# One-hots for the destination expansion of a graph attention pass: made by VectorE in one comparison, not by ScalarE in four steps

## What was changed

In pass two VectorE compares the destination numbers of six tiles with each partition's node number at once and writes the bf16 one-hots of the coming half, into `onehot_t` for even halves and `away_t` for odd ones. ScalarE does nothing in this pass. TensorE waits for one-hots once for each half, and SyncE reloads a buffer of destination numbers after the comparison that read it.

```diff
+        def onehots_t(L, p):
+            return away_t if L and p // RING % 2 else onehot_t
...
                         if with_rows:
-                            sp.wait_ge(far[L], v * HALVES + h + 2)
+                            sp.wait_ge((far[0], hot_t[1])[L], v * HALVES + h + 2)
...
             def expand(L, width, w, v, p):
-                pe.wait_ge(hot_t[L], v * PAIRS + p + 2)
+                if L == 0:
+                    pe.wait_ge(hot_t[0], v * PAIRS + p + 2)
+                elif p % RING == 0:
+                    pe.wait_ge(hot_t[1], v * HALVES + p // RING + 2)
...
-                        mm = pe.matmul(px[:, j, 0:width], onehot_t[:, j, :], flat(parts[:, bass.ds(w, 1), a, 0:width]),
+                        mm = pe.matmul(px[:, j, 0:width], onehots_t(L, p)[:, j, :], flat(parts[:, bass.ds(w, 1), a, 0:width]),
...
-            with act.Fori(0, total) as v:
-                w = window_of(act, v)
-                for p in range(PAIRS):
-                    if p % RING == 0:
-                        node_distances(1, w, v, p // RING)
-                    node_onehots(1, v, p)
...
+            def node_onehots(w, v, h):
+                dve.wait_ge(drow_in[1][h % 2], v * (8 * HALVES) + (h // 2) * 16 + 16)
+                dve.tensor_scalar(onehots_t(1, h * RING)[:], drow[:, h % 2], nnode[:, bass.ds(w, 1)], 0.0, ALU.add, ALU.is_equal).then_inc(hot_t[1], 1)
+
+            node_onehots(window_of(dve, 0), 0, 0)
             with dve.Fori(0, total) as v:
-                    t0 = dve.value_load(vtab[0:1, bass.ds(v, 1)], min_val=0, max_val=T - 1)
+                    t0, w, after = dve.value_load(vtab[0:1, bass.ds(v, 1)], min_val=0, max_val=T - 1), window_of(dve, v), window_of(dve, v + 1)
                     for half in range(HALVES):
                         base = v * (HALVES * ZSTEPS) + half * ZSTEPS
+                        if half + 1 < HALVES:
+                            node_onehots(w, v, half + 1)
+                        else:
+                            node_onehots(after, v + 1, 0)
```

## The computation

```python
proj_s = feature @ W_s.T
proj_t = feature @ W_t.T
z = proj_s[src] + proj_t[dst]
z = jnp.where(z >= 0, z, NEG_SLOPE * z)
e = (z @ W_attn.T)[:, 0]
...
alpha = e_exp / denom[src]
agg = jax.ops.segment_sum(feature[src] * alpha[:, None], dst, num_segments=n)
```

## Where the time went without the edit

| | us |
|---|---|
| median of 3 runs | 5014.68 (5006.17 to 5906.27) |
| the profiled execution | 5000.83 |
| its span | 4999.0 |
| PE busy | 2818.3 (56%) |
| DVE busy | 2258.5 (45%) |
| ACT busy | 1325.7 (27%) |
| POOL busy | 2792.8 (56%) |

### One profiled run, no edit

The page is one execution under the profiler, slowest core; times in us unless marked ns, Lnnn a source line. Parts: engine busy times, 40 slices in busy tenths (PEclk is TensorE's granted clock), DMA queues, the critical chain, the costliest instruction groups (busy, mean ns, idle before and its releaser), DMA issues. The chain is left out here.

```text
span 4999.0 us, 58820 instructions
## 1 busy us (share of the span) xinstructions
PE 2818.3 (56%) x11852; PEld 1985.2 (40%) x11853; DVE 2258.5 (45%) x6300; ACT 1325.7 (27%) x3525; POOL 2792.8 (56%) x2790
## 2 busy tenths in 40 slices
PE   6566666666666688433333344346945555555445
PEld 3344444444444566222222222226933333333333
DVE  5555555556555433455444555445622222222222
ACT  0455555555555433222222222220000000000000
POOL 0555555555555311566666666665656666666664
PEclk9788888878788789666666666665566766666666
DMA  3556555556565400344444444442033333333334
GB/s 134 158 171 175 173 166 174 169 170 177 168 172 172 94 32 32 98 109 108 109 108 108 111 108 109 109 108 22 0 107 88 91 88 88 89 92 89 86 91 91
DMA packets 263566, 567.76 MB, mean 114 GB/s; under 512 B 85152, under 2 KB 143189, under 8 KB 263534
## 3 DMA queue, kind: packets, MB, share of 16 engines
q0 software_dynamic: 158400, 472.95, 34.4%
q1 hardware_dynamic: 98072, 83.12, 6.2%
q10 hardware_dynamic: 7062, 11.34, 0.6%
HBM read 547.35 MB, written 16.56 MB: 113 GB/s over the span
## 5 line engine op out<-in xcount | busy, mean ns | idle before, releaser
L596 PE MATMUL ps_px<-sb_parts,sb_onehot_t 128*128 x5400 | 986.4, 346 | 947.6 <-DVEq L1252 724.9
L499 POOL DMA_INDIRECT sb_x<-kv_rows,sb_idx x900 | 882.0, 980 | 776.6 <-DVE sb_msg L1121 410.9
L499 POOL DMA_INDIRECT sb_slots<-proj_rows,sb_idx x900 | 863.5, 959 | 571.3 <-DVEq L1252 283.8
L596 PEld LDWEIGHTS ps_px<-sb_parts,sb_onehot_t 128*128 128x128 bf16 x5400 | 637.4, 122 | 1314.1 <-issue 532.0
L499 POOL DMA_INDIRECT sb_slots<-feat_rows,sb_idx x900 | 856.5, 952 | 502.3 <-issue 236.0
L751 PE MATMUL ps_pa<-sb_slots,sb_onehot 128*128 128x256 f32 x1800 | 655.1, 520 | 508.9 <-DVE sb_onehot L1403 220.6
L610 PE MATMUL ps_pa<-sb_msg,sb_onehot 128*128 128x264 f32 x1800 | 637.2, 487 | 396.8 <-DVE sb_msg L1121 350.3
L751 PEld LDWEIGHTS ps_pa<-sb_slots,sb_onehot 128*128 128x128 f32 x1800 | 445.7, 263 | 704.2 <-issue 415.0
L819 ACT ACTIVATE sb_onehot_t<-sb_away_t 128x256 bf16<-128x256 bf16 x900 | 361.5, 410 | 1019.8 <-remote 614.7
L1106 DVE TENSOR_TENSOR sb_prod<-ps_px,sb_x 128x512 f32<-128x512 f32 x450 | 309.6, 688 | 647.0 <-remote 388.8
L610 PEld LDWEIGHTS ps_pa<-sb_msg,sb_onehot 128*128 128x128 f32 x1800 | 384.4, 236 | 535.9 <-DVE sb_msg L1121 373.8
(11 more groups left out here) (188 smaller groups left out, 2123.9 us busy)
## 6 DMA issues: line engine op xcount, KB each, us to landing
sb_drow<-dst_short SPq DMA_DIRECT2D x304, 192.0 KB
sb_x<-kv_rows,sb_idx POOLq DMA_INDIRECT x900
sb_slots<-proj_rows,sb_idx POOLq DMA_INDIRECT x900
sb_slots<-feat_rows,sb_idx POOLq DMA_INDIRECT x900
kv_rows<-sb_slots ACTq DMA_DIRECT2D x25, 256.0 KB, 2.0
sb_idx<-in_src SPq DMA_DIRECT2D x234, 6.0 KB
proj_rows<-sb_wqkv SPq DMA_DIRECT2D x25, 129.0 KB, 2.3
sb_tr<-in_xt SPq DMA_DIRECT2D x25, 128.0 KB, 2.9
```

What stands on the lines that cost most here:

```text
L499: pool.indirect_dma_start(out=gat[L][:, j % S, 0:width], out_offset=None, in_=rows, in_offset=bass.IndirectOffsetOnAxis(ap=idx[:, j:j + 1] ...
L596: mm = pe.matmul(px[:, j, 0:width], onehot_t[:, j, :], flat(parts[:, bass.ds(w, 1), a, 0:width]), start=(a == 0), stop=(a == 2))
```

## Forecast, written ahead of the run

The prediction took pass two to be bound by GpSimd's 900 gathers, about 1,365 us including some 250 us of stalls. Removed and added work summed to near zero, perhaps 20 us gained: 4,995 us, range 4,905 to 5,075 us.

## Timing with the edit

New time over old: 1.0029, so close to no change.

| | before | after |
|---|---|---|
| median of 42 runs, us | 4997.87 | 5015.10 |
| ratio, with its 95% interval | | 1.0029 [1.0019, 1.0040] |
| span of the profiled execution, us | 4999.0 | 5001.6 |
| ScalarE busy, us | 1325.7 | 1011.3 |
| VectorE busy, us | 2258.5 | 2309.9 |

314 us of ScalarE's work are gone and the kernel is 0.3% slower, some 15 us. The last line of the table is taken from GpSimd's timeline of the two traces: the stretch of gathers is 10.4 us longer after. That is one execution of each kernel, and these two differ by only 2.6 us as a whole, so it points to pass two but doesn't prove that all of the 15 us are there.

The account below looks back on a forecast made before the run.

Parts of the forecast that it names:

- That ScalarE's one-hot work is off the path: Pass two: ScalarE's distance, 0.94 us per half, and three truncations of 0.42 us don't set the end.
- That the comparison costs little on VectorE: Head of each half in pass two: at most 1.03 us, 150 times, 155 us, mostly falling where VectorE waits.
- the two extra register loads fall once for each visit, 25 times: VectorE in pass two: two added loads per visit, 25 visits, given no time of their own in the near-zero sum.
- VectorE's chain made longer by the comparison, its wait and the loads: Rival, between stall and freed slot: 75 x 1.3, about 100 us, 5,110 us; chance 0.17 for slower by over 2%.
- The other rival: Truncations' traffic or semaphores cause the common stall, half of 250 us goes: about 4,880 us; chance 0.2 for over 2% faster.
- The small gain, 20 us, from a freer start after a stop and from spread transfers: Pass two: perhaps 20 us gained, ScalarE's chain no longer sharing the start after a stall, destination-row transfers being spread.
- That the stop of GpSimd stays: Pass two: stalls of some 3.3 us per six pairs, 75 times, about 250 us, laid to the gathers' load, remain.

## Review

### Why the prediction was wrong

The prediction was 4,995 us, a gain of some 20 us on the 5,014.68 us that the kernel before took in its first three runs. Measured was a loss of 0.29% [0.19%, 0.40%]: the size was nearly nothing, as forecast, and the sign was wrong. That the time after, 5015.10 us, is nearly the 5,014.68 us of the first runs is chance: over 42 runs the kernel before took 4997.87 us.

The main cause of the loss is two register loads that VectorE makes at the head of each visit, with which it fetches the window numbers that the comparison needs. Added alone to the kernel before they cost 20 us.

**That ScalarE's one-hot work is off the path: right, as far as the runs can tell.** The prediction read this from ScalarE and VectorE standing still together. With ScalarE's work gone, the comparison in its place and the two loads left out, the kernel took 0.9987 [0.9969, 1.0005] of the time before, so 314 us less of ScalarE are worth 7.6 us by the medians and at most some 16 us by the interval, which also holds no gain at all.

**That the comparison costs little on VectorE: right, though mis-sized.** The bound was 1.03 us each, from an add of 516 float columns in 0.69 us; it measured 0.42 us for 768 columns. Made twice in each half, it left the time where it was (5020.49 us against 5020.44 us with none). 768 columns in 0.42 us are 1.8 for each ns. The Trainium skill, "VectorE: DVE Perf Modes", section "Specifications", gives VectorE a clock of 0.96 GHz, by which that is some two columns a cycle (an estimate). The Trainium skill, "SBUF — State Buffer", section "SBUF: two separate sides", warns that a VectorE operation in a two-port mode locks GpSimd out while it would write its descriptors; whether this comparison runs in such a mode no run here shows, and twice the comparisons cost no time, so if that happens it is not on the path.

**The step that failed: "the two extra register loads fall once for each visit, 25 times", and were put in the sum at zero.** The two loads of window numbers at the head of VectorE's visit, added alone to the kernel before and used by nothing, made it 1.0041 [1.0027, 1.0055] of its time, 20 us, which is as much as the whole change costs or more. The kernel after without them, with the comparison in place against a fixed column, took 5002.98 us, 0.9987 [0.9969, 1.0005] of the time before on its chip, where two kernels with the loads took 5020.44 and 5020.49 us. In the traces the median visit went from 54.80 us before to 55.53 us after and back to 54.63 us without the loads; over the pass that is 10 to 12 us. So the two loads cost 0.5 to 0.8 us for each visit, 12 to 20 us in 25 visits.

That is their net cost. What VectorE spends on them is more, and can be read from its gap at the head of a visit. With one load, as before the change, it was 1.42 to 1.47 us; with the two added alone it was 2.84 to 2.88 us in the visits where it stayed short, so 0.7 us for each load. The Trainium skill, "DMA: Bandwidth & Descriptors", section "Latency and other measured facts", gives a `tensor_load` a floor of about 600 ns, without saying from which memory; the 0.7 us here agree with it, if these loads are of that kind. In 14 of the 25 visits of the kernel after the gap was 7.1 to 7.5 us: there the pause in which VectorE stands until GpSimd has stopped falls on the loads (it went on 2.0 to 2.4 us after the last gather had been issued, in all 14), and GpSimd's stop behind it was 3.9 to 4.3 us, where the mean of the stops before the change is 3.4 us. Most of the long gap is no loss, since VectorE stands still in this way without the two loads as well, only at another place (7.24 us before an add, in the kernel without them). What reaches the end shows in GpSimd's stops: 74 in the pass, after twelve gathers nearly always, became 86, in many visits after 10, 14 and 12. That the loads do this by shifting VectorE against the gathers is likely; why the uneven rhythm is the longer one was not worked out.

The prediction had this direction among its rivals, VectorE's chain made longer by the comparison, its wait and the loads. It priced it at about 100 us, paid for every six pairs; the loads are paid for once in eighteen pairs and the comparison not at all. (The other rival, half of the 250 us of stops gone from 5,014.68 us, makes 4,890 us and not 4,880 us.)

**The small gain, 20 us, from a freer start after a stop and from spread transfers: not seen.** Without the loads 7.6 us are left by the medians, and 20 us lie outside the interval. As for the transfers: in the kernel without one-hots the broadcasts of destination rows, and VectorE's wait for them, were taken out as well, and the time went from 1.0020 to 1.0004 of the time before, with intervals that overlap. If the 150 transfers are worth some 9 us when they vanish, where they stand is likely worth less.

**That the stop of GpSimd stays: right; its cause stays open.** In the kernel before GpSimd issues gathers every 1.25 us and stops for some 3.4 us after each twelve; the stops of over 1 us within the pass add up to 251.5 us before and 255.8 us after. Ruled out as the main cause are ScalarE (it does nothing in this pass after the change, and the stops are there), the comparison and the broadcasts (without both the stops add up to 258.2 us). The bytes are a small part at most: with 512 B for each row in place of 1,032 B the kernel took 1.0011 [0.9999, 1.0023] of the time before, and the stops still add up to 224.8 us. Freeing the slots right after the pair's own add didn't help either: it made the kernel 2.0% slower than the one before the change and some 1.7% slower than the one after, with 106 stops, because VectorE itself had stood, for 7.65 us in the stretch read, and started only 2.8 us after GpSimd's last gather had been issued. What the stretches show is that in the second part of a run of gathers VectorE, TensorE and SyncE slow down and stop, at times even VectorE between two steps that depend only on itself (1.28 us idle), and that they start together 2.0 to 2.8 us after the last gather was issued. The Trainium skill, "DMA: Bandwidth & Descriptors", section "Anatomy of one DMA — SWDGE (gpsimd) path", puts the fixed cost of one such transfer at about 2 us; the 2.0 to 2.8 us behind the last gather are near that, and the longer waits of the pairs before are not explained by it. Whether late semaphores or something else stops the other engines was not tried.

### What to carry to other kernels

When several engines stand still and start at the same moment, taking work from one of them gains little or nothing; first find out what ends the common wait. Give a price to everything that a change adds at the head of a loop. A register load is no busy time in any row: look for it as idle time of its engine at the head of the loop, compare that gap before and after, and then measure what of it reaches the end (here 0.7 us for each load in the gap, 0.25 to 0.4 us in the time). Judge the rhythm of a loop by all its passes and not by one: one visit here said 0.96 us longer, the median of 24 said 0.73 us. And compare a run with the kernel that it was made from, not only with the oldest one.

### What the runs showed of the hardware

Two register loads added at the head of VectorE's loop, used by nothing, made its gap there 1.4 us longer where it stayed short, and the kernel 20 us slower in 25 visits (4955.13 us against 4934.92 us). A release that comes earlier can make the whole slower: with the slots freed ahead of the next add the stretch of gathers took 1446.2 us against 1376.8 us, short waits of VectorE for its own adds included. A VectorE comparison of 768 int16 columns against a value per partition, with bf16 out, took 0.42 us, where the add of 516 float columns with one operand in PSUM took 0.69 us. And a gather of 128 rows kept GpSimd busy for 0.97 us with 1,032 B a row and for 0.97 us with 512 B (967 and 965 ns): half of the bytes changed nothing there.
